# Attention with a null token and a mixture of experts on one core: values in 32-column tiles, spreading copies at other places, odd queries' transposes ahead of the values

## The chip, the cores and the metric

The kernel runs on one core of a Trainium2 chip. The metric is the device time of one execution in microseconds (us): 2250.44 us is the median of three runs of the kernel before (2248.3 to 2253.66).

## The reference

All data are float32; x is 4 batches of 1024 rows of 512. The first layer is attention with 16 query heads of 64 and a single key and value head. A null token (one key, one value, one bias per head) stands in front of the 1024 keys. The mask is causal, and a relative bias comes from a small network.

```
xn = ln(x, g_norm); q = (xn @ Wq) in 16 heads; k, v = xn @ Wkv
k, v = null token in front of k, v;  q = l2norm(q) * q_scale;  k = l2norm(k) * k_scale
sim = q @ k^T * 8 + bias;  causal mask;  attn = softmax(sim)
x = x + ln((attn @ v) @ Wout, g_out)
```

The second layer is a mixture of 8 experts, two per row, beside shared experts. The change doesn't touch it.

## The kernel before, in words

A short set-up makes the bias table and the weights. Attention then goes batch by batch (4 of them), and the expert layer follows (`moe.tensor` and its like). Within a batch there are 8 **pairs** of heads (n), and 4 **windows** of two pairs each (d = 0 to 3, `windows` on each engine, L685, L1039 and L1412). Between two batches stands a stage with the output projection (`Y`, L1015).

A pair has ten **fills** (`FILLS`, L174), so a window has 20. A fill takes one or two tiles of 128 keys against up to 512 queries, for both heads. It goes through four steps:

- `scores` (L850, TensorE): keys times queries, one head on each half of the array's rows, into psS.
- `exp` (L573, ScalarE): E = exp of psS.
- `weigh` (L1247, VectorE): E times the exponentiated bias EB.
- `values` (L874) and `sums` (L892, TensorE): E against V into bank 0 of psV, with 64 columns of the array to a head, and E against the mask into bank 1, with four tiles of 32 columns. A tile of the sums takes every other block of 64 queries of one head, so that 512 sums lie in 256 columns.

Fills 0 and 3 of a pair begin an accumulation: the null token's share comes first, into the values by one matmul of 512 columns (L870) and into the sums by two of 256 (L884). Fills 0 to 2 end the first half of the queries, fills 3 to 9 the second.

When a half is done, VectorE copies the values out (`ev`, L1255) and ScalarE the sums (`den`, L579). The reciprocal is made by ScalarE (`r0`, L584 and L585) and VectorE (`rr`, L1259 and L1261). Then **spreading copies** (`rx0` and `rx1`, L595, four ScalarE copies each) bring the reciprocals from 32-row blocks to all 64 rows of a head, and `norm` (L1269, VectorE) multiplies the values by them.

Each window also makes the next window's queries: projections (`Qa`, `Qb`, L915), squares (`sq`, L606), their sums (`red`, L1275), roots (`y`, L611), scaling (`qn`, L1283), transposes for the window's odd pair (`TQo`) and the next even pair (`TQe`, L934) and high and low parts (`hi`, L620, and `lo`, L1290). The null token's weights follow: `pz` (L1297), `nexp` (L624), `pn` (L1305), transposes `NT` (L944), `eh` (L631) and `el` (L1311). In the last window of a batch (d = 3) the next batch's input (`T`, L961; `xh`, `xl`, `kv`, L971; `kvc`, L1345) takes the place of the queries.

The order on each engine is written out by hand. A window runs 10 iterations `it`, with two fills in each. TensorE makes the scores of fills 2it and 2it+1, the values of the two fills before, then their sums. ScalarE makes `exp`, VectorE `weigh`. Every other step has a slot, named by `it` and "pre", "mid" or "end", in the tables PE_*, ACT_* and DVE_* (L193 to L225). On TensorE "pre" is behind the scores, "mid" between the values of the two fills, "end" behind the sums. On the other engines the three slots stand before, between and behind the two `exp` or `weigh`. The number behind a step's name in ACT_D and DVE_D is a half of a pair, counted from the window's first; -1 and -2 are the two halves that the window before left over.

```
                    for it in range(10):
                        scores(F)
                        scores(F + 1)
                        beside(table, it, "pre", steps)
                        if d or it:
                            values(F - 2)
```

Of the kernel before, what the change touches and what calls it, by code (L numbers as in the profile page):

```python
# [197 lines left out]
PE_X = {(1, "pre"): (("T", 0),), (1, "mid"): (("TQo", 0),), (2, "mid"): (("TQo", 1),), (3, "mid"): (("T", 1),), (3, "end"): (("T", 2),),  # L198
        (4, "mid"): (("T", 3),), (4, "end"): (("kv", 0),), (5, "end"): (("T", 4),), (6, "pre"): (("T", 5),), (6, "mid"): (("T", 6),),
        (6, "end"): (("T", 7),), (7, "mid"): (("kv", 1),), (8, "pre"): (("kv", 2),), (8, "end"): (("Qa", 0),), (9, "mid"): (("Qb", 0),)}  # L200
ACT_N = {(0, "mid"): (("eh", 0),), (0, "end"): (("eh", 1),)}
# [59 lines left out]
def attention(nc, a, sb, dr, sem, psum, out):  # L261
# [94 lines left out]
    with block_ctx as block:  # L356
# [150 lines left out]
        def _(act):  # L507
# [177 lines left out]
            def windows(b, more):  # L685
                for d in range(4):
# [1594 lines left out]
```

## Time and profile before

| | before |
|---|---|
| median of 3 runs | 2250.44 us |
| profiled execution | 2250.2 us |
| its span, first to last instruction | 2248.5 us |
| TensorE busy | 2068.8 us (92%) |
| VectorE busy | 1260.7 us (56%) |
| ScalarE busy | 1036.3 us (46%) |
| mean granted clock of TensorE | 0.961 |

The windows lie between 152 and 1447 us of the span; a window of d = 1 or 2 takes some 65.4 us. PE is TensorE, DVE VectorE, ACT ScalarE, PEld a weight load. A row of the profile names the engine and the line. In the names, "x" and a number counts hardware instructions; a float32 matmul of the program is two of them. A shape such as 128*64 is rows by columns of the array in use. "Idle before" is how long the engine had nothing to do, and behind the arrow stands what ended that.

### The profile page before, as it was taken

The numbers are of one execution on the slowest core, as the hardware profiler recorded it, in microseconds if no ns is written. First come the engines' busy times: TensorE is split into PE (matmuls) and PEld (weight loads), VectorE is DVE, ScalarE is ACT, GpSimd is POOL, SyncE is SP. The second block draws the span as 40 slices with busy tenths as digits, with TensorE's granted clock in tenths as the row PEclk, the third lists the DMA queues.
The fourth block names the chain that finished last, engine by engine and source line by source line (L and its number), as shares of the span: only waits on it lengthen the run. The fifth ranks groups of instructions, "written<-read, shape, count | busy, mean of one in ns | idle before, by whom it ended". The sixth has DMA issues, their size and how long they took to land.

```text
span 2248.5 us, 36356 instructions
## 1 busy us (share of the span) xinstructions
PE 2068.8 (92%) x13358; PEld 1340.2 (60%) x13359; DVE 1260.7 (56%) x2577; ACT 1036.3 (46%) x1932; POOL 153.6 (7%) x219
## 2 busy tenths in 40 slices
PE   4679998999999899999999999898879999999898
PEld 2465555685655686555686555477754444444676
DVE  7756677566667666667566666764322222222367
ACT  3336776536667535777535766721112222222111
POOL 0000000000000000000000000003710000000454
PEclk9779999999999999999999999999989999999999
DMA  5152011134111034111035102148952222222586
GB/s 168 58 171 87 21 57 57 54 110 129 57 57 57 20 117 155 57 57 53 15 118 165 57 20 95 38 159 304 382 178 90 93 84 93 93 85 92 166 278 220
DMA packets 149601, 245.63 MB, mean 109 GB/s; under 512 B 19392, under 2 KB 69184, under 8 KB 147408
## 3 DMA queue, kind: packets, MB, share of 16 engines
q1 hardware_dynamic: 127472, 196.41, 26.4%
q0 software_dynamic: 10240, 33.56, 4.2%
q10 hardware_dynamic: 11744, 13.67, 1.8%
q8 instruction: 97, 1.59, 0.3%
q14 instruction: 48, 0.39, 0.1%
HBM read 155.45 MB, written 88.15 MB: 108 GB/s over the span
## 4 chain that ended last, share of the span: by engine, by line
PE 74%; DVE 10%; ACT 6%; issue 5%; DMA 4%; POOL 0%; SPq 0%; ACTq 0%; DVEq 0%; POOLq 0%
PE psS L2029 11%; PE psV L874 10%; PE psS L850 8%; PE psQ L915 8%; PE psS L1015 6%; PE psT L2053 5%; PE psV L892 5%; PE psS L1972 4%; ACT rs L595 2%; PE psV L1015 2%; ACT E L573 2%; DMA xres<-x_rows 2%; PE psV L2017 1%; PE psQ L971 1%; PE psV L884 1%
## 5 line engine op out<-in xcount | busy, mean ns | idle before, releaser
L1247 DVE TENSOR_TENSOR E<-E,EB 128x1024 f32<-128x1024 f32 (+3 forms) x384 | 359.9, 955 | 192.8 <-ACT E L573 191.7
L573 ACT ACTIVATE E<-psS,negc 128x1024 f32<-128x1024 f32 (+1 forms) x320 | 328.1, 1026 | 116.4 <-PE psS L850 112.8
L874 PE MATMUL psV<-E,V 128*64 128x512 f32 (+3 forms) x1536 | 305.9, 514 | 4.0 <-DVE E L1247 4.0
L850 PE MATMUL psS<-QT,KT 64*128 64x512 f32 (+3 forms) x2304 | 266.6, 367 | 29.2 <-ACT E L573 29.2
L2029 PE MATMUL psS<-wgu,xeT 128*128 x576 | 259.5, 593 | 0.0
L850 PEld LDWEIGHTS psS<-QT,KT 64*128 64x128 f32 x2304 | 189.7, 191 | 83.9 <-ACT E L573 41.4
L595 ACT ACTIVATE rs<-den 32x256 f32<-32x256 f32 x512 | 211.9, 414 | 31.1 <-DVE den L1261 25.0
L915 PE MATMUL psQ<-Wst,xnTh 128*128 128x256 f32 x896 | 178.7, 298 | 4.9 <-issue 4.1
L2187 DVE TENSOR_TENSOR lh<-psS,lh 128x256 f32<-128x256 f32 x72 | 30.6, 425 | 243.2 <-ACT lh L1924 243.2
L874 PEld LDWEIGHTS psV<-E,V 128*64 128x64 f32 x1536 | 91.1, 140 | 126.2 <-issue 101.9
L2029 PEld LDWEIGHTS psS<-wgu,xeT 128*128 128x128 f32 x576 | 104.3, 191 | 103.7 <-issue 103.6
L892 PE MATMUL psV<-E,V 128*32 128x256 f32 (+3 forms) x3072 | 165.1, 333 | 0.0
L915 PEld LDWEIGHTS psQ<-Wst,xnTh 128*128 128x128 f32 x896 | 140.1, 193 | 32.1 <-issue 24.2
L892 PEld LDWEIGHTS psV<-E,V 128*32 128x32 f32 x3072 | 75.7, 109 | 106.6 <-issue 77.3
L2053 PE MATMUL psT<-wd,heT 128*128 x288 | 136.7, 597 | 0.9 <-issue 0.9
L1924 ACT ACTIVATE lh<-psS 128x256 f32<-128x256 f32 x72 | 27.7, 384 | 222.1 <-PE psS L2029 222.1
L915 PE MATMUL psQ<-Wst,xnTl 128*128 128x256 f32 x448 | 127.0, 284 | 0.0
L1806 POOL MEMSET upper<- 128x128 f32 x1 | 0.2, 205 | 1442.0 <-PE psV L892 1442.0
L1015 PE MATMUL psS<-Woh,AOh 128*128 128x512 f32 x192 | 80.9, 421 | 11.0 <-DVE AOl L1382 11.0
L1255 DVE COPY AO<-psV 128x512 f32<-128x512 f32 x64 | 44.1, 690 | 75.9 <-PE psV L892 75.5
L915 PEld LDWEIGHTS psQ<-Wst,xnTl 128*128 128x128 f32 x448 | 86.3, 193 | 0.0
L1931 ACT ACTIVATE yo<-psT 128x512 f32<-128x512 f32 x72 | 43.0, 597 | 93.1 <-PE psT L2053 93.1
(320 smaller groups left out, 3416.7 us busy)
## 6 DMA issues: line engine op xcount, KB each, us to landing
EB<-bias_rows SPq DMA_DIRECT2D x32, 1024.0 KB, 6.1
sorted_rows<-zero SPq DMA_DIRECT2D x4, 4608.0 KB, 22.5
xe<-sorted_rows SPq DMA_DIRECT2D x72, 256.0 KB, 2.7
expert_rows<-yo SPq DMA_DIRECT2D x72, 256.0 KB, 2.0
Wst<-wq_parts SPq DMA_DIRECT2D x16, 1024.0 KB, 8.4
xtok<-in_x SPq DMA_DIRECT2D x8, 1024.0 KB, 9.4
xt<-in_x SPq DMA_DIRECT2D x32, 256.0 KB, 2.9
x_rows<-y SPq DMA_DIRECT2D x32, 256.0 KB, 2.0
```

The lines of the kernel that those rows point to most:

```text
L573: act.activation(E[:, F % 4, :, 0:w], psS[F % 2][:, :, 0:w], ACT.Exp, bias=sb["negc"][:]).then_inc(e["exp_made"], 1)
L595: ins = act.activation(blocks(rs0[to:to + QD, 512 * (m % 2):512 * (m % 2 + 1)], x), rc[at:at + QD, m % 2].rearrange("p (n q) -> p n q", q= ...
L850: ins = pe.matmul(psS[F % 2][:, h, at:at + w], KT[rows, ks, j * P:(j + 1) * P], QT[rows, n % 2, qs, q:q + w], start=(s == 0), stop=(s == 2))
L874: pe.matmul(psV[DH * h:DH * (h + 1), 0, q - 512 * c:q - 512 * c + w], V3[:, j, 0:DH], E[:, F % 4, h, at:at + w], start=False, stop=(f + 1 ...
L892: ins = pe.matmul(psV[rows, 1, to:to + w // 2].rearrange("p (n q) -> p n q", q=DH), V3[:, j, DH:DH + QD], blocks(E[:, F % 4, h, at:at + w] ...
L915: ins = pe.matmul(q_bank(X)[:, 256 * i:256 * (i + 1)], xn_hl[x][:, k, t * P:(t + 1) * P], Wst[buf][:, w, k], start=(k + s == 0), stop=(k = ...
L1015: ins = pe.matmul(y_bank(t), (AOh, AOl)[x][:, t % 2, g], (sb["Woh"], sb["Wol"])[w][:, g], start=(g + s == 0), stop=(g == 7 and s == 2))
L1247: ins = dve.tensor_tensor(E[:, F % 4, :, at:at + w], E[:, F % 4, :, at:at + w], EB[n % 2][:, :, q - P * j:q - P * j + w], ALU.mult)
L1255: dve.tensor_copy(AO[:, n % 8, 512 * c:512 * (c + 1)], psV[:, 0]).then_inc(e["ev_made"], 1)
L1972: ins = pe.matmul(ps.rearrange("p (u t) -> p u t", t=P), sgu[w_][:, k, at_ + q * P:at_ + (q + 1) * P], x[:, x_, :, k], start=(k + s == 0), ...
L2029: ins = pe.matmul(G[u], xeT[:, u, k, :], wgu[:, bass.ds(x, 1), k, :].rearrange("p a n -> p (a n)"), start=(k == 0), stop=(k == KD - 1))
L2053: ins = pe.matmul(Y[1], heT[:, u, k, :], wd[:, bass.ds(x, 1), k, :].rearrange("p a n -> p (a n)"), start=(k == 0), stop=(k == MD // P - 1))
```

## The change

- `values` splits each head's 64 columns into two tiles of 32, so that it uses the array as `sums` does, with twice as many matmuls.
- The null token's two matmuls for the sums move from `sums` to `values`, behind its matmul for the values. The wait for `den` moves with them.
- In TensorE's tables, `TQo 0` goes from the middle of iteration 1 to in front of its values, and `T 1`, `T 3`, `T 6` and `Qb 0` of the window d = 3 leave the middle of an iteration too.
- The spreading copies of a window's third half (`rx` 2) go from iteration 9 to iteration 1 of the next window (there as half -2), but for d = 3, which keeps them, in iterations 8 and 9 (ACT_L). Those of half -1 go from iterations 2 and 3 to both ends of iteration 3. `r0`, `rr` and `norm` move with them.
- Between batches the last half's spreading copies and `norm` go behind the first steps of the output projection.

```diff
-PE_Q = {(1, "pre"): (("Qa", 0),), (1, "mid"): (("TQo", 0),), (2, "mid"): (("TQo", 1), ("Qb", 0)), (3, "end"): (("Qa", 1),),
+PE_Q = {(1, "pre"): (("TQo", 0), ("Qa", 0)), (2, "mid"): (("TQo", 1), ("Qb", 0)), (3, "end"): (("Qa", 1),),
...
-PE_X = {(1, "pre"): (("T", 0),), (1, "mid"): (("TQo", 0),), (2, "mid"): (("TQo", 1),), (3, "mid"): (("T", 1),), (3, "end"): (("T", 2),),
...
+PE_X = {(1, "pre"): (("T", 0), ("TQo", 0)), (2, "mid"): (("TQo", 1),), (3, "pre"): (("T", 1),), (3, "end"): (("T", 2),),
+        (4, "pre"): (("T", 3),), (4, "end"): (("kv", 0),), (5, "end"): (("T", 4),), (6, "pre"): (("T", 5), ("T", 6)),
+        (6, "end"): (("T", 7),), (7, "mid"): (("kv", 1),), (8, "pre"): (("kv", 2),), (8, "end"): (("Qa", 0),), (9, "end"): (("Qb", 0),)}
...
-ACT_D = {(0, "end"): (("den", -1),), (1, "mid"): (("r0", -1),), (1, "end"): (("hi_o", 0),), (2, "mid"): (("den", 0), ("rx0", -1)),
-         (2, "end"): (("hi_o", 1),), (3, "pre"): (("rx1", -1),), (3, "mid"): (("r0", 0),), (4, "mid"): (("rx0", 0),), (5, "mid"): (("rx1", 0),),
-         (5, "end"): (("den", 1),), (6, "mid"): (("r0", 1),), (7, "mid"): (("den", 2), ("rx0", 1)), (8, "pre"): (("rx1", 1),),
-         (8, "mid"): (("r0", 2),), (9, "pre"): (("rx0", 2),), (9, "mid"): (("rx1", 2),)}
+ACT_D = {(0, "end"): (("den", -1),), (1, "pre"): (("rx0", -2),), (1, "mid"): (("r0", -1),), (1, "end"): (("rx1", -2), ("hi_o", 0)),
+         (2, "mid"): (("den", 0),), (2, "end"): (("hi_o", 1),), (3, "pre"): (("rx0", -1),), (3, "mid"): (("r0", 0),), (3, "end"): (("rx1", -1),),
+         (4, "mid"): (("rx0", 0),), (5, "mid"): (("rx1", 0),), (5, "end"): (("den", 1),), (6, "mid"): (("r0", 1),),
+         (7, "pre"): (("rx0", 1),), (7, "mid"): (("den", 2), ("rx1", 1)), (7, "end"): (("r0", 2),)}
+ACT_L = {(8, "mid"): (("rx0", 2),), (9, "pre"): (("rx1", 2),)}
...
-         (2, "end"): (("lo_o", 1),), (3, "end"): (("norm", -1), ("rr", 0)), (5, "end"): (("ev", 1), ("norm", 0)), (6, "end"): (("rr", 1),),
-         (7, "pre"): (("ev", 2),), (8, "mid"): (("norm", 1),), (8, "end"): (("rr", 2),), (9, "end"): (("norm", 2),)}
+         (2, "end"): (("norm", -2), ("lo_o", 1)), (3, "end"): (("rr", 0),), (4, "pre"): (("norm", -1),), (5, "end"): (("ev", 1), ("norm", 0)),
+         (6, "end"): (("rr", 1),), (7, "pre"): (("ev", 2),), (8, "pre"): (("rr", 2), ("norm", 1))}
+DVE_L = {(9, "mid"): (("norm", 2),)}
...
                     pe.matmul(psV[:, 0], sel[:, 3 * (n % 2)], cols, start=True, stop=False, skip_group_check=True)
+                    pe.wait_ge(e["den_made"], 2 * n + c)
+                    for x in range(2):
+                        pe.matmul(psV[:, 1, 0:256].rearrange("p (n q) -> p n q", q=DH), sel[:, 3 * (n % 2) + 1 + x],
+                                  blocks(cols, x), start=(x == 0), stop=False, skip_group_check=True)
                 for j, c, at in FILLS[f]:
                     q, w = span(j, c)
                     for h in range(2):
-                        pe.matmul(psV[DH * h:DH * (h + 1), 0, q - 512 * c:q - 512 * c + w], V3[:, j, 0:DH],
-                                  E[:, F % 4, h, at:at + w], start=False, stop=(f + 1 in ENDS), skip_group_check=True)
+                        for x in range(2):
+                            rows = slice(DH * h + QD * x, DH * h + QD * (x + 1))
+                            pe.matmul(psV[rows, 0, q - 512 * c:q - 512 * c + w], V3[:, j, QD * x:QD * (x + 1)],
+                                      E[:, F % 4, h, at:at + w], start=False, stop=(f + 1 in ENDS), skip_group_check=True)
...
                 r0(16 * b + 15)
-                for part in range(2):
-                    rx(16 * b + 15, part)
...
+                    if i < 2:
+                        rx(16 * b + 15, i)
```

Three places show what moves. The first is TensorE in iteration 1 of the window d = 2 of batch 1, from the end of `Qa 0` to the next scores. Of before:

```order
L915 MATMUL psQ<-Wst_63,xnTl 128x256
L870 MATMUL psV<-eT,sel 128x512
L874 MATMUL psV<-E,V_84 64x512 x2
L934 MATMUL psT<-ident,qn 128x128 x4
L874 MATMUL psV<-E,V_84 64x384 x2
L874 MATMUL psV<-E,V_84 64x128 x2
L884 MATMUL psV<-eT,sel 128x256 x2
L892 MATMUL psV<-E,V_84 32x256 x4
L892 MATMUL psV<-E,V_84 32x192 x4
L892 MATMUL psV<-E,V_84 32x64 x4
L850 MATMUL psS<-QT,KT 128x512 x12
```

Of the change (lines are two to eight later):

```order
L917 MATMUL psQ<-Wst_63,xnTl 128x256
L872 MATMUL psV<-eT,sel 128x512
L875 MATMUL psV<-eT,sel 128x256 x2
L882 MATMUL psV<-E,V_84 32x512 x4
L882 MATMUL psV<-E,V_84 32x384 x4
L882 MATMUL psV<-E,V_84 32x128 x4
L894 MATMUL psV<-E,V_84 32x256 x4
L894 MATMUL psV<-E,V_84 32x192 x4
L894 MATMUL psV<-E,V_84 32x64 x4
L852 MATMUL psS<-QT,KT 128x512 x12
```

The first number is the rows of psV that a matmul writes, so the columns of the array that it uses. The whole-array matmuls of the null token now stand together, the transposes (L934) have gone ahead of `Qa 0`, and values and sums follow each other with the same shape of tile.

The second place is ScalarE from the squares `sq 3` in iteration 8 of the window d = 1 to the first `exp` of the next window. Of before:

```order
L606 ACTIVATE qn<-psQ 128x512
L611 ACTIVATE small<-small 128x8
L612 ACTIVATE small<-small 128x8
L595 ACTIVATE rs_88<-den 32x4x64 x4
L573 ACTIVATE E<-psS,negc 128x1024
L624 ACTIVATE small<-small,negc 128x32
L595 ACTIVATE rs_88<-den 32x4x64 x4
L573 ACTIVATE E<-psS,negc 128x2x256
L620 ACTIVATE QT<-psT 128x512
L573 ACTIVATE E<-psS,negc 128x1024
```

Of the change:

```order
L608 ACTIVATE qn<-psQ 128x512
L613 ACTIVATE small<-small 128x8
L614 ACTIVATE small<-small 128x8
L575 ACTIVATE E<-psS,negc 128x1024
L626 ACTIVATE small<-small,negc 128x32
L575 ACTIVATE E<-psS,negc 128x2x256
L622 ACTIVATE QT<-psT 128x512
L575 ACTIVATE E<-psS,negc 128x1024
```

The eight spreading copies have left the two places in front of iteration 9's `exp`.

The third place is ScalarE in iteration 1 of the next window, from `den` of the half -1 to the first `exp` of iteration 2. Of before:

```order
L579 ACTIVATE den<-psV 128x256
L573 ACTIVATE E<-psS,negc 128x2x256
L584 ACTIVATE den<-den 128x256
L585 ACTIVATE den<-den 128x256
L573 ACTIVATE E<-psS,negc 128x1024
L620 ACTIVATE QT<-psT 128x512
L573 ACTIVATE E<-psS,negc 128x1024
```

Of the change:

```order
L581 ACTIVATE den<-psV 128x256
L597 ACTIVATE rs_88<-den 32x4x64 x4
L575 ACTIVATE E<-psS,negc 128x2x256
L586 ACTIVATE den<-den 128x256
L587 ACTIVATE den<-den 128x256
L575 ACTIVATE E<-psS,negc 128x1024
L597 ACTIVATE rs_88<-den 32x4x64 x4
L622 ACTIVATE QT<-psT 128x512
L575 ACTIVATE E<-psS,negc 128x1024
```

The same eight copies now stand in front of iteration 1's first `exp` and behind its second.

## Rows read from the trace of the kernel before

**Rows 1.** The page, part 1: busy time of each engine and share of the span.

```profile
PE 2068.8 (92%) x13358; PEld 1340.2 (60%) x13359; DVE 1260.7 (56%) x2577; ACT 1036.3 (46%) x1932; POOL 153.6 (7%) x219
```

**Rows 2.** Stretches: length, busy PE, PEld, DVE, ACT, POOL (instructions); clock, DMA share, GB/s.

```profile
558.30:623.70 65.40, 62.57 (x564) 38.02 (x564) 42.72 (x76) 45.69 (x86) 0.00 (x0) 0.97 0.15 49
689.20:765.00 75.80, 69.92 (x603) 43.11 (x606) 49.83 (x87) 49.12 (x90) 0.00 (x0) 0.95 0.12 42
1378.60:1447.00 68.40, 56.13 (x496) 28.17 (x496) 44.03 (x58) 51.24 (x86) 0.35 (x2) 0.93 0.15 51
```

**Rows 3.** Chain of waits, batch 1, d = 2, iterations 2, 3: start, us, what.

```profile
642.68 0.59 PE psT L934 x4
643.27 1.44 PE psQ L915 x12
644.70 0.23 PE psV L870
644.93 1.01 PE psV L874 x4
645.94 0.43 PE psV L884 x2
646.37 0.57 PE psV L892 x8
646.94 1.59 PE psS L850 x12
648.53 1.87 PE psV L874 x8
650.40 1.00 PE psV L892 x16
651.40 1.62 PE psQ L915 x12
```

**Rows 4.** Timeline, batch 1, from d = 1 to d = 2: start, us, instruction, [idle before].

```profile
620.85 1.70 ACT L595 ACTIVATE rs<-den 32x256 f32<-32x256 f32 x4 [0.34 <-DVE den L1261]
...
622.34 0.20 DVE L1297 TENSOR_TENSOR small<-small 128x32 f32<-128x32 f32 x1
...
622.69 0.66 PE L934 MATMUL psT<-ident,qn 128*128 128x128 f32 x4
...
623.72 1.29 DVE L1247 TENSOR_TENSOR E<-E,EB 128x768 f32<-128x768 f32 x2 [1.19 <-ACT E L573]
623.74 0.96 PE L850 MATMUL psS<-QT,KT 64*128 64x512 f32 x6 [0.40 <-ACT E L573]
623.92 1.69 ACT L595 ACTIVATE rs<-den 32x256 f32<-32x256 f32 x4
...
626.36 0.69 DVE L1247 TENSOR_TENSOR E<-E,EB 128x512 f32<-128x512 f32 x1 [1.34 <-ACT E L573]
626.38 1.32 PE L850 MATMUL psS<-QT,KT 64*128 64x384 f32 x12 [1.67 <-ACT E L573]
...
626.97 0.19 DVE L1305 TENSOR_TENSOR small<-small,enull 128x32 f32<-128x32 f32 x1
627.07 0.68 DVE L1290 TENSOR_TENSOR QT<-psT,QT 128x512 fp32r<-128x512 f32 x1
...
634.22 0.47 PE L915 MATMUL psQ<-Wst,xnTh 128*128 128x256 f32 x2 [0.63 <-issue]
```

**Rows 5.** The 3.42 us behind that stall (columns of rows 2).

```profile
627.04:630.46 3.42, 3.27 (x20) 1.76 (x18) 2.45 (x5) 1.47 (x3) 0.00 (x0) 0.50 0.59 159
```

**Rows 6.** Who waited for whom, TensorE: us in total, times, longest.

```profile
PE psS L850 <- ACT E L573: 29.2, 29, 2.6
...
PE psS L1015 <- DVE AOl L1382: 11.0, 4, 3.7
...
PE psQ L961 <- DVE kvs L1345: 6.5, 3, 2.2
```

**Rows 7.** The page, part 5: weight loads of the sums (busy, mean ns of one).

```profile
L892 PEld LDWEIGHTS psV<-E,V 128*32 128x32 f32 x3072 | 75.7, 109 | 106.6 <-issue 77.3
```

More of the change, by code:

```diff
@@ L194 @@
 PE_TAIL = {(0, "pre"): (("T1", 6),), (0, "mid"): (("T1", 7), ("lg", 6)), (0, "end"): (("lg", 7),)}
-PE_Q = {(1, "pre"): (("Qa", 0),), (1, "mid"): (("TQo", 0),), (2, "mid"): (("TQo", 1), ("Qb", 0)), (3, "end"): (("Qa", 1),),
+PE_Q = {(1, "pre"): (("TQo", 0), ("Qa", 0)), (2, "mid"): (("TQo", 1), ("Qb", 0)), (3, "end"): (("Qa", 1),),
         (4, "end"): (("Qb", 1),), (5, "end"): (("Qa", 2),), (6, "pre"): (("Qb", 2),), (7, "mid"): (("Qa", 3),),
         (8, "end"): (("TQe", 0), ("Qb", 3)), (9, "end"): (("TQe", 1),)}
-PE_X = {(1, "pre"): (("T", 0),), (1, "mid"): (("TQo", 0),), (2, "mid"): (("TQo", 1),), (3, "mid"): (("T", 1),), (3, "end"): (("T", 2),),
-        (4, "mid"): (("T", 3),), (4, "end"): (("kv", 0),), (5, "end"): (("T", 4),), (6, "pre"): (("T", 5),), (6, "mid"): (("T", 6),),
-        (6, "end"): (("T", 7),), (7, "mid"): (("kv", 1),), (8, "pre"): (("kv", 2),), (8, "end"): (("Qa", 0),), (9, "mid"): (("Qb", 0),)}
+PE_X = {(1, "pre"): (("T", 0), ("TQo", 0)), (2, "mid"): (("TQo", 1),), (3, "pre"): (("T", 1),), (3, "end"): (("T", 2),),
+        (4, "pre"): (("T", 3),), (4, "end"): (("kv", 0),), (5, "end"): (("T", 4),), (6, "pre"): (("T", 5), ("T", 6)),
+        (6, "end"): (("T", 7),), (7, "mid"): (("kv", 1),), (8, "pre"): (("kv", 2),), (8, "end"): (("Qa", 0),), (9, "end"): (("Qb", 0),)}
@@ L693, in windows @@
                     head = (ACT_TAIL if b else {}) if d == 0 else ACT_N
-                    table = together(head, ACT_Q, ACT_D) if d < 3 else together(head, ACT_D)
+                    table = together(head, ACT_Q, ACT_D) if d < 3 else together(head, ACT_D, ACT_L)
                     if d < 3:
@@ L873, in values @@
                     for h in range(2):
-                        pe.matmul(psV[DH * h:DH * (h + 1), 0, q - 512 * c:q - 512 * c + w], V3[:, j, 0:DH],
-                                  E[:, F % 4, h, at:at + w], start=False, stop=(f + 1 in ENDS), skip_group_check=True)
+                        for x in range(2):
+                            rows = slice(DH * h + QD * x, DH * h + QD * (x + 1))
+                            pe.matmul(psV[rows, 0, q - 512 * c:q - 512 * c + w], V3[:, j, QD * x:QD * (x + 1)],
+                                      E[:, F % 4, h, at:at + w], start=False, stop=(f + 1 in ENDS), skip_group_check=True)
             def sums(F):
-                n, f = divmod(F, NF)
-                if f in (0, 3):
-                    pe.wait_ge(e["den_made"], 2 * n + f // 3)
-                    cols = eT[:, 512 * (f // 3):512 * (f // 3 + 1)]
-                    for x in range(2):
-                        pe.matmul(psV[:, 1, 0:256].rearrange("p (n q) -> p n q", q=DH), sel[:, 3 * (n % 2) + 1 + x],
-                                  blocks(cols, x), start=(x == 0), stop=False, skip_group_check=True)
+                f = F % NF
                 for j, c, at in FILLS[f]:
@@ L1421, in windows @@
                     head = (DVE_TAIL if b else {}) if d == 0 else DVE_N
-                    table = together(head, DVE_Q, DVE_D) if d < 3 else together(head, DVE_D)
+                    table = together(head, DVE_Q, DVE_D) if d < 3 else together(head, DVE_D, DVE_L)
                     if d < 3:
@@ L1539, in _ @@
                 rr(16 * b + 15)
-                norm(16 * b + 15)
                 if more:
@@ L1546, in _ @@
                     std(b, i)
+                    if i == 2:
+                        norm(16 * b + 15)
                     if i + 2 < NT:
```

## The prediction

> **What bounds the kernel now.** I read the busy times first: TensorE works 92% of the span, VectorE 56%, ScalarE 46% [rows 1]. That is a mean over stages, so the next view is the table of stretches. A window of d = 1 takes 65.40 us with TensorE busy for 62.57. The window d = 3 takes 75.80 with 69.92, and the last of all 68.40 with 56.13, where TensorE is plainly not alone in setting the pace [rows 2]. So a window with d from 0 to 2 is TensorE's, but for some 2.8 us.
>
> Next comes what TensorE's own time consists of, in the chain of waits. Eight instructions of the values take 1.87 us and four take 1.01. Four more cost 0.86, so a block of values carries a fixed 0.15. For the sums 16 take 1.00 and eight 0.57, so 0.43 for eight and a fixed 0.14. The null token's two matmuls for the sums take 0.43 between the values and the sums. Projections of the same width take 1.44/12 = 0.12 each behind transposes, so 0.19 of the 0.43 is fixed. The projections themselves take 1.62 behind the sums, and 1.44 behind transposes, which use the array as they do: 0.18 less [rows 3]. Each fixed part stands where the shape of the tiles changes. That is what the change does away with.
>
> Last I read the border between two windows, in the timeline. ScalarE makes four spreading copies in 1.70 us and four in 1.69, each time just ahead of an `exp`. The new window's scores wait 0.40 and then 1.67 us for those `exp` [rows 4]. The 3.42 us from 627.04 on are granted 0.50 of the clock (1.2 GHz), and TensorE is busy for 3.27 of them [rows 5]. Another 0.63 us go at the projections, which wait for the null token's weights [rows 4]. Scores wait 29.2 us in all for `exp` [rows 6]; most of it is this stall, at the 12 borders inside the batches.
>
> **Values and null token: blocks that go.** In the windows with d from 0 to 2 the order holds 12 blocks of values where d = 0 and 13 where d = 1 or 2, so 4 x 12 + 8 x 13 = 152 in the four batches. In the change each is one block with the sums behind it, which keeps its own fixed 0.14. That saves 152 x 0.15 = 22.8 us. The null token's pair for the sums now follows its matmul for the values, of the same shape: 48 pairs x 0.19 = 9.1 us. `TQo 0` no longer splits a block, and takes the start from `Qa 0`: 12 x 0.18 = 2.2 us. Together **34.1 us**, nothing of it hidden, as TensorE is the bound there. The bounds are 34.1 and, if the fixed part of the values stays, 11.3.
>
> The columns that stream stay the same: two tiles at once with 64 columns become four with 32. No row shows 512 columns in four tiles. Eight instructions of the sums (two passes of four tiles, 256 columns) take 0.43, thus 0.86 for 512; four of the values (two passes of two tiles, 512 columns) take 0.86 too [rows 3]. I take the same pace.
>
> The number of weight loads does change. The values will issue as many as the sums, 3072, and half of them, 1536, are new. A load of 32 columns takes 109 ns [rows 7]. Sixteen loads are 1.74 us, and the sums' sixteen take 1.00 us with all their matmuls [rows 3], so loads lie beside each other and beside matmuls. I cost the new ones at nothing. If this cover went, each would cost up to 0.109 us.
>
> The Trainium skill says otherwise ("TensorE: Matmul & The Clock Gate", Part 3: Packing small matmuls): a weight load runs beside matmuls in flight only when it is in another group of rows, and all these tiles use all the rows. By that rule 1536 loads would stand on the path, some 167 us by the trace's own duration, and the sum would come out slower; the sums' rows speak against it.
>
> The wait for `den` now stands ahead of the values, and behind it those and the sums. ScalarE's `den` has been put no later. Where TensorE gets to fill 3, a transpose and a projection (0.59 + 1.44) lie between the end of the half and this wait [rows 3]. I cost it at nothing. In the last window no projection covers it.
>
> **Spreading copies: the border.** Without them the first scores' 0.40 and 1.67 go. What is late next is `NT`, which waits for `pn` and `lo`. Counted on VectorE from the end of `pz` at 622.54: weighing 1.29 and 0.69, `pn` 0.19, `lo` 0.68, which gives 625.39. TensorE ends its transposes at 623.35, and two fills of scores (1.59) bring it to 624.94 [rows 3, 4]. So a wait of 0.45 takes their place; with the links between engines I take 0.65. The stall of some 2 us gone, I expect full clock, so the 3.27 us of work at 0.50 shrink by 1.6. With `NT` that much earlier, and `TQo 0` in front of `Qa 0`, the 0.63 goes too. So a border gives 0.40 + 1.67 + 1.6 + 0.63 - 0.65 = 3.65; I take 3.5. Eight borders lead into windows with d = 1 or 2: **28 us**. The bounds are 0 (the copies stop TensorE in iteration 1 instead) and 8 x 4.3 = 34 (no new wait).
>
> The copies themselves aren't gone: 3.39 us of ScalarE stand in iteration 1 now. In these windows TensorE has over 6 us of its own there (scores, `TQo 0`, `Qa 0`, values, sums), which covers them.
>
> **Windows d = 3.** In batches 0 to 2 the same border would give 3.5, and 17 blocks of values and four null pairs 17 x 0.15 + 4 x 0.19 = 3.3. But up to `T 5`, which waits 2.2 us for `kvs` each time [rows 6], VectorE and ScalarE set the pace, and this window gets 3.39 us of copies more in iteration 1, in front of the parts that VectorE waits for. So I take 3.5 + 3.3 - 3.4 = 3.4, three times: **10 us** (bounds 0 and 20).
>
> **Between batches.** `Y` waits 3.7 us at the longest, 11.0 in four times, for VectorE's low parts [rows 6]. Four copies of 1.69 no longer stand ahead of the window's last `exp`, so what VectorE does behind it starts up to 1.7 earlier. The last half's copies, now inside the projection stage, hold up a square by a few tenths. I take 1.0, three times: **3 us** (bounds 0 and 5).
>
> **Last window.** TensorE waits there anyway [rows 2], ScalarE gets 3.4 us more, and the border gives 3.5: nothing (bounds -3 and 5). Set-up and experts are the same.
>
> **Sum.** 34 + 28 + 10 + 3 = 75. The profiled execution took 2250.2 us (span 2248.5), the median of the runs is 0.24 above it. 2250.2 - 75 = **2175 us**.
>
> **Rivals.**
> - *The copies only change places (2202 us).* `exp` of iteration 1's two fills comes up to 3.39 us later, the scores of iteration 2 wait, and the eight borders give back 8 x 3.39 = 27. For it: ScalarE also has the null token's parts, `den` and `r0` there. Against: at the old place TensorE had nothing else to do, and here it has. Chance 0.17.
> - *The fixed part stays (2198 us).* If the 0.15 belongs to another bank of psV rather than to another shape of tile, 22.8 us come back. For it: both change at once, from values to sums. Against: transposes and projections show 0.18 less without a change of shape, in different banks [rows 3]. Chance 0.10.
> - *Slower: the loads come into the open.* 1536 new loads x 0.109 = 167 us [rows 7] would give 2250.2 - 75 + 167 = 2342. It decides from 75/1536 = 0.049 us per load. Against: the sums [rows 3]. Chance 0.05. The skill's rule on groups of rows, above, is this case.
> - *The change does nothing measurable*, since gains and new waits cancel: 2250. Chance 0.02.
>
> **How the numbers follow.** The forecast has the remaining 0.66. Its own ends are 2159 (no new wait at the borders, 6 less, and the windows d = 3 in full, 10 less) and 2192 (half of the borders' 28 and a third of the d = 3 windows' 10 lost). To hold the time 8 times in 10 the range must take in the second rival and most of the first, so it reaches from **2158 to 2212**. A measurement of this kernel tells 0.2% (4.5 us) from no change. Faster holds the forecast and the first two rivals, 0.93; same 0.02; slower 0.05.
>
> **What would show each step.** In the profile after: no idle time of over 0.2 us ahead of the scores at a border, and no stretch at 0.50 of the clock behind it; values and sums in one block, sixteen and sixteen instructions in some 2.7 us (2.87 now [rows 3]); the null token's three matmuls within 0.5 us; a wait of `NT` of about 0.65; a window d = 1 or 2 in some 59 us. I am wrong if four tiles with 512 columns take clearly more than 0.43 us a pass, or if scores wait in iterations 1 to 3 for an `exp` behind the copies.

## The result, and the profile after

| | before | after |
|---|---|---|
| median of the runs | 2249.43 us (4 runs, 2248.3 to 2253.66) | 2164.16 us (4 runs, 2161.27 to 2165.95) |
| ratio, 95% interval | | 0.9616 [0.9599, 0.9634] |
| profiled execution, its span | 2250.2, 2248.5 us | 2165.95, 2164.2 us |
| mean granted clock of TensorE | 0.961 | 0.968 |

The change gains 85.3 us; 75 were forecast, and the time lies within the range. I begin with the engines and the stretches, as ahead of the prediction. Line numbers are those of the changed kernel: scores L852, values L882, sums L894, `exp` L575, spreading copies L597. The page after, part 1, which answers to [rows 1]:

```profile
PE 2007.4 (93%) x14894; PEld 1345.1 (62%) x14895; DVE 1258.8 (58%) x2577; ACT 1030.0 (48%) x1932; POOL 153.7 (7%) x219
```

Stretches of the kernel after, batch 1's windows d = 1 and 3, the last window, and the 6.2 us behind a border (columns of [rows 2]):

```profile
533.40:592.30 58.90, 58.27 (x663) 38.23 (x662) 42.74 (x77) 45.56 (x86) 0.00 (x0) 1.00 0.16 55
651.40:725.10 73.70, 66.64 (x707) 43.63 (x707) 50.92 (x92) 51.05 (x95) 0.00 (x0) 0.95 0.12 44
1298.60:1360.70 62.10, 51.88 (x618) 29.31 (x618) 45.66 (x61) 52.93 (x91) 0.91 (x3) 1.00 0.19 68
592.30:598.50 6.20, 6.07 (x87) 4.27 (x86) 4.58 (x9) 5.01 (x8) 0.00 (x0) 1.00 0.56 151
```

A window d = 1 now takes 58.90 us where it took 65.40 [rows 2], and TensorE is idle for 0.6 of them. VectorE and ScalarE do as much as before. Behind the border the clock is granted in full, where it was 0.50 [rows 5].

The same border in the timeline, which answers to [rows 4]:

```profile
591.39 0.19 DVE L1299 TENSOR_TENSOR small<-small 128x32 f32<-128x32 f32 x1
591.50 1.89 DVE L1249 TENSOR_TENSOR E<-E,EB 128x768 f32<-128x768 f32 x3
...
592.28 1.78 PE L852 MATMUL psS<-QT,KT 64*128 64x512 f32 x18
...
593.30 0.18 DVE L1307 TENSOR_TENSOR small<-small,enull 128x32 f32<-128x32 f32 x1
593.40 0.68 DVE L1292 TENSOR_TENSOR QT<-psT,QT 128x512 fp32r<-128x512 f32 x1
...
594.19 0.60 PE L946 MATMUL psT<-ident,small 128*4 128x128 f32 x4
...
598.80 0.63 PE L936 MATMUL psT<-ident,qn 128*128 128x128 f32 x4 [0.18 <-ACT eT L634]
...
598.96 1.68 ACT L597 ACTIVATE rs<-den 32x256 f32<-32x256 f32 x4
...
599.72 0.47 PE L917 MATMUL psQ<-Wst,xnTh 128*128 128x256 f32 x2 [0.30 <-issue]
```

All 18 matmuls of the scores run in one piece; the waits of 0.40 and 1.67 are gone. `NT` (L946) follows 0.13 behind their end (592.28 + 1.78), and what is left are 0.18 ahead of `TQo 0` and 0.30 ahead of `Qa 0`. The copies stand behind them, in iteration 1. The blocks, in the chain of waits (start, us, what):

```profile
609.21 0.24 PE psV L875 x2
609.44 0.99 PE psV L882 x8
610.44 0.43 PE psV L894 x8
610.87 1.58 PE psS L852 x12
612.45 1.85 PE psV L882 x16
614.31 0.86 PE psV L894 x16
```

Values and sums of one iteration take 1.85 + 0.86 = 2.71 us (2.87 in [rows 3]); the sums, which now follow tiles of their own shape, lost the 0.14, and the values kept 1.85 of 1.87. Further, the null token's pair takes 0.24 instead of 0.43. Who waited for whom on TensorE, which answers to [rows 6]:

```profile
PE psS L1017 <- DVE AOl L1384: 7.9, 4, 2.3
PE psV L872 <- issue: 7.0, 5, 1.7
PE psQ L963 <- DVE kvs L1347: 6.5, 3, 2.2
...
PE psS L852 <- ACT E L575: 4.3, 7, 1.1
```

The scores wait 4.3 us in all for `exp`, where they waited 29.2. Nearly new is the second row: in the windows d = 3 the null token's values (L872) wait 1.7 us each time, where they waited 0.27 before.

### The profile page after: what moved, and what is told of

Its sections match the earlier page's. It is cut to its first block, busy times and chain, and to the rows that moved or that the text cites. A ratio compares the mean times of both kernels' runs of the same rounds, so it can differ in the third digit from the quotient of the medians.

```text
span 2164.2 us, 39428 instructions
## 1 busy us (share of the span) xinstructions
PE 2007.4 (93%) x14894; PEld 1345.1 (62%) x14895; DVE 1258.8 (58%) x2577; ACT 1030.0 (48%) x1932; POOL 153.7 (7%) x219
## 4 chain that ended last, share of the span: by engine, by line
PE 75%; DVE 12%; ACT 5%; issue 4%; DMA 3%; POOL 0%; SPq 0%; ACTq 0%; DVEq 0%; POOLq 0%
PE psS L2032 11%; PE psV L882 9%; PE psS L852 8%; PE psQ L917 8%; PE psS L1017 6%; PE psT L2056 6%; PE psS L1975 5%; PE psV L894 4%; PE psV L1017 2%; PE psV L2020 1%; ACT E L575 1%; DVE E L1249 1%; PE psQ L973 1%; PE psT L936 1%; DMA xres<-x_rows 1%
## 5 line engine op out<-in xcount | busy, mean ns | idle before, releaser
L575 ACT ACTIVATE E<-psS,negc 128x1024 f32<-128x1024 f32 (+1 forms) x320 | 326.5, 1025 | 79.0 <-PE psS L852 74.3
L882 PE MATMUL psV<-E,V 128*32 128x512 f32 (+3 forms) x3072 | 291.1, 497 | 1.9 <-DVE E L1249 1.8
L852 PE MATMUL psS<-QT,KT 64*128 64x512 f32 (+3 forms) x2304 | 264.1, 363 | 4.5 <-ACT E L575 4.3
L852 PEld LDWEIGHTS psS<-QT,KT 64*128 64x128 f32 x2304 | 187.5, 188 | 59.1 <-issue 20.9
L597 ACT ACTIVATE rs<-den 32x256 f32<-32x256 f32 x512 | 211.5, 413 | 13.1 <-DVE den L1263 7.0
L894 PE MATMUL psV<-E,V 128*32 128x256 f32 (+3 forms) x3072 | 160.4, 326 | 0.0
L882 PEld LDWEIGHTS psV<-E,V 128*32 128x32 f32 x3072 | 79.3, 110 | 126.5 <-issue 98.7
L894 PEld LDWEIGHTS psV<-E,V 128*32 128x32 f32 x3072 | 94.4, 110 | 89.5 <-issue 57.7
L1871 ACT ACTIVATE lh<-psS 128x512 f32<-128x512 f32 x32 | 19.1, 597 | 149.6 <-PE psS L1975 148.5
L1975 PE MATMUL psS<-near,sguh 128*128 128x512 f32 x256 | 84.4, 408 | 5.9 <-DVE lh L2159 5.9
```

The source lines that it names most:

```text
L575: act.activation(E[:, F % 4, :, 0:w], psS[F % 2][:, :, 0:w], ACT.Exp, bias=sb["negc"][:]).then_inc(e["exp_made"], 1)
L597: ins = act.activation(blocks(rs0[to:to + QD, 512 * (m % 2):512 * (m % 2 + 1)], x), rc[at:at + QD, m % 2].rearrange("p (n q) -> p n q", q= ...
L852: ins = pe.matmul(psS[F % 2][:, h, at:at + w], KT[rows, ks, j * P:(j + 1) * P], QT[rows, n % 2, qs, q:q + w], start=(s == 0), stop=(s == 2))
L882: pe.matmul(psV[rows, 0, q - 512 * c:q - 512 * c + w], V3[:, j, QD * x:QD * (x + 1)], E[:, F % 4, h, at:at + w], start=False, stop=(f + 1 ...
L894: ins = pe.matmul(psV[rows, 1, to:to + w // 2].rearrange("p (n q) -> p n q", q=DH), V3[:, j, DH:DH + QD], blocks(E[:, F % 4, h, at:at + w] ...
L1975: ins = pe.matmul(ps.rearrange("p (u t) -> p u t", t=P), sgu[w_][:, k, at_ + q * P:at_ + (q + 1) * P], x[:, x_, :, k], start=(k + s == 0), ...
```

## The experiments

All were timed against the kernel before on the same chip (medians of it 2248.45 to 2249.87 us). Two tables gather what they show. The first divides each profiled span, by the first scores of windows and iterations; "stage" is iteration 9 of a window d = 3 with the stage behind it, and "rest" the set-up, the last iteration and the experts.

| kernel | d = 0 (4) | d = 1, 2 (8) | d = 3, its 0 to 8 (3) | stage (3) | last window, its 0 to 8 | rest | median us |
|---|---|---|---|---|---|---|---|
| before | 250.8 | 524.9 | 210.6 | 239.8 | 55.4 | 966.9 | 2249.43 |
| tiles alone | 247.6 | 515.5 | 208.1 | 238.1 | 54.9 | 968.7 | 2235.59 |
| copies alone | 250.4 | 495.1 | 198.2 | 227.3 | 50.3 | 962.2 | 2197.86 |
| old copies | 241.6 | 503.3 | 205.6 | 240.0 | 53.2 | 967.2 | 2213.01 |
| null in sums | 245.6 | 483.2 | 203.9 | 230.3 | 50.4 | 961.7 | 2176.85 |
| values 64 | 244.8 | 483.1 | 199.9 | 228.7 | 50.2 | 965.5 | 2172.54 |
| old transposes | 241.5 | 479.2 | 197.5 | 231.8 | 51.7 | 965.9 | 2167.78 |
| the change | 240.6 | 473.5 | 201.4 | 231.8 | 49.2 | 967.7 | 2164.16 |
| three moves | 242.1 | 473.4 | 191.7 | 230.3 | 49.0 | 969.4 | 2153.33 |
| six moves | 239.0 | 473.5 | 185.2 | 230.3 | 49.0 | 960.2 | 2141.34 |

The second has the median length of each iteration in the eight windows d = 1 and 2:

| it | 0 | 1 | 2 | 3 | 4 | 5 | 6 | 7 | 8 | 9 |
|---|---|---|---|---|---|---|---|---|---|---|
| before | 8.78 | 7.71 | 6.79 | 6.08 | 5.90 | 5.57 | 6.52 | 6.40 | 6.48 | 5.34 |
| tiles alone | 7.69 | 8.33 | 6.62 | 5.94 | 5.76 | 5.41 | 6.66 | 6.23 | 6.33 | 5.34 |
| old copies | 8.23 | 7.21 | 6.28 | 6.17 | 5.76 | 5.44 | 6.36 | 5.90 | 6.32 | 5.34 |
| null in sums | 4.95 | 7.60 | 6.62 | 5.94 | 5.76 | 5.41 | 6.66 | 6.23 | 6.32 | 4.72 |
| values 64 | 4.95 | 7.27 | 6.60 | 6.08 | 5.90 | 5.57 | 6.33 | 6.19 | 6.47 | 4.87 |
| old transposes | 4.96 | 8.00 | 6.29 | 5.93 | 5.76 | 5.41 | 6.32 | 5.89 | 6.32 | 4.72 |
| the change | 4.96 | 7.28 | 6.28 | 5.92 | 5.76 | 5.41 | 6.33 | 5.90 | 6.32 | 4.72 |

**Tiles alone.** The kernel before with the values in tiles of 32 columns:

```
+                        for x in range(2):
+                            rows = slice(DH * h + QD * x, DH * h + QD * (x + 1))
+                            pe.matmul(psV[rows, 0, ...], V3[:, j, QD * x:QD * (x + 1)], ...)
```

> The kernel before, with the values alone cut into tiles of 32 columns; the null token's sums still stand between the values and the sums, and all copies and transposes are where they were. My theory (the fixed 0.15 us belongs to the shape of the tiles): of the 152 blocks of the windows d = 0 to 2, 48 are still cut in two by the null token's pair, so 104 x 0.15 = 15.6 us go there, and up to 3 x 13 x 0.15 = 5.9 in the windows d = 3: 2227 to 2234 us. Rival 'bank': values and sums still lie in different banks, nothing goes: 2249. Rival 'loads': 1536 new weight loads come into the open, up to 167 us slower; any time above 2251 speaks for it.

Measured 2235.59 us, 0.9944 [0.9931, 0.9958]. It is 0.6% faster, clear of its interval, so "bank" and "loads" fall, but the gain, 2248.45 - 2235.59 = 12.9 us, is under the 15.6 to 21.5 that I expected. By the second table the iterations 2 to 5, 7 and 8 are 0.14 to 0.17 shorter. Iteration 9 stands in front of the stall and stays. Iteration 6 is 0.14 longer. The null token's pair is not the reason: it takes 0.43 there as before. The scores are, 1.51 us instead of 1.36: the weight loads of their second fill wait for an `exp` that stands behind four spreading copies. So here TensorE, now quicker, meets ScalarE (batch 1, d = 2; timeline, and the pair in the chain of waits):

```profile
655.85 1.12 ACT L573 ACTIVATE E<-psS,negc 128x1024 f32<-128x1024 f32 x1
657.02 0.53 PEld L850 LDWEIGHTS psS<-QT,KT 64*128 64x128 f32 x6 [0.21 <-ACT E L573]
```

```profile
661.68 0.43 PE psV L886 x2
```

**Values 64.** The changed kernel with the old tiles of the values (the lines above taken back).

> The changed kernel, with the values alone back in tiles of 64 columns. My theory (shape): every block of values gets its fixed part back, 152 x 0.15 = 22.8 us in the windows d = 0 to 2, and between 0 and 3 x 17 x 0.15 = 7.6 in the windows d = 3, which wait for other engines too: 2187 to 2195 us, against 2164 for the change. Rival 'bank': no difference, 2164. Rival 'loads': 1536 loads fewer, so faster than 2164.

Measured 2172.54 us, 0.9671 [0.9655, 0.9687]: slower than the change by 8.4, under what I expected. The fixed part is there, of the size I had given it. The chain of waits of this kernel:

```profile
620.98 1.87 PE psV L880 x8
622.85 1.00 PE psV L892 x16
```

2.87 us again, though the null token's pair stays joined and the bank is the same as in the change: shape, not bank. By the second table each of the iterations 2 to 5 and 7 to 9 is 0.15 longer for every block in it (two in 2 and 7). But iterations 0, 1 and 6 are not longer at all: TensorE waits there behind a border (0 and 1), and in 6 its scores took 1.35 us where the change's, which wait for `exp` as in the run with the tiles alone, take 1.50. So nine of a window's twelve blocks count. In the windows d = 3, which wait for other engines, nothing shows (199.9 against 201.4, with two stretches of 3.4 us at half clock against four). The windows d = 0 to 2 lose 4.2 + 9.6 = 13.8 us; the whole program loses less, at a mean clock of 0.973 in its profile against 0.968.

**Null in sums.** The changed kernel with the null token's pair of matmuls moved back into `sums`:

```
-                    pe.wait_ge(e["den_made"], 2 * n + c)
-                    for x in range(2):
-                        pe.matmul(psV[:, 1, 0:256]..., sel[:, 3 * (n % 2) + 1 + x], blocks(cols, x), ...)
```

> The changed kernel, with the null token's two matmuls for the sums back between the values and the sums. My theory: 48 blocks are cut again and pay 0.15 for the second start of 32-column tiles and 0.19 for the second start of full tiles, 16.3 us, and up to 12 x 0.34 = 4.1 in the windows d = 3: 2180 to 2185 us. Rival: the place of the null token's pair is worth nothing, since its matmuls run beside the others: 2164.

Measured 2176.85 us, 0.9695 [0.9678, 0.9712], 12.7 over the change. The chain of waits:

```profile
609.96 1.86 PE psV L878 x24
611.82 0.43 PE psV L888 x2
612.25 1.00 PE psV L896 x24
```

Against the change the pair costs 0.19 more and the sums 0.14 more, and iterations 1, 2, 6 and 7 are each 0.32 to 0.34 longer: the 0.34 of the expectation. In the windows d = 0 to 2 that is 5.0 + 9.7 = 14.7 us. The whole program lost less, since the column "rest", where nothing was edited, is 6.0 shorter in this profile, at a mean clock of 0.970 against 0.968.

**Old copies.** The changed kernel with ACT_D, DVE_D and the stage as before (`rx0 2` and `rx1 2` again in iteration 9, ahead of the last `exp`):

```
-ACT_D = {..., (1, "pre"): (("rx0", -2),), ..., (1, "end"): (("rx1", -2), ("hi_o", 0)), ...
+ACT_D = {..., (1, "end"): (("hi_o", 0),), ..., (9, "pre"): (("rx0", 2),), (9, "mid"): (("rx1", 2),)}
```

> The changed kernel, with ScalarE's spreading copies and the VectorE steps that go with them (rr, norm) where they were before, in the windows and in the stage between batches; tiles, null token's sums and transposes stay as changed. My theory: the stall at the borders comes back, 8 x 3.5 = 28 us into windows d = 1 and 2, and with it what the move gave in the windows d = 3, between the batches and in the last window, 10 to 18 us: 2202 to 2210. In its profile the scores at a border wait for exp again, and the clock falls to half behind it. Rival: with shorter blocks of values TensorE would have met the copies elsewhere anyway, and the move gave little of its own: 2164 to 2180.

Measured 2213.01 us, 0.9848 [0.9833, 0.9863]: 48.9 us over the change, 29.8 of them in the windows d = 1 and 2. A wait of TensorE, then the border into batch 1's window d = 1 in its timeline, then the clock of the 3.41 us behind it (columns of [rows 2]):

```profile
PE psS L850 <- ACT E L573: 31.4, 31, 2.1
```

```profile
549.70 0.96 PE L850 MATMUL psS<-QT,KT 64*128 64x512 f32 x6 [0.55 <-ACT E L573]
552.34 1.54 PE L850 MATMUL psS<-QT,KT 64*128 64x384 f32 x12 [1.68 <-ACT E L573]
```

```profile
552.75:556.16 3.41, 3.41 (x24) 1.99 (x24) 2.70 (x5) 1.47 (x3) 0.00 (x0) 0.50 0.55 138
```

The stall comes back at every border, with the same tiles as the change; half clock behind it comes back at five of the eight. At the borders into the windows d = 2 of the batches 1 to 3 the same stall, 1.67 to 1.68 us, is followed by full clock. Batch 1's, then its windows d = 1 and 2:

```profile
615.16 1.08 PE L850 MATMUL psS<-QT,KT 64*128 64x384 f32 x12 [1.68 <-ACT E L573]
```

```profile
549.70:612.52 62.82, 60.11 (x660) 38.71 (x660) 42.53 (x77) 45.49 (x86) 0.00 (x0) 0.97 0.16 52
612.52:674.70 62.18, 58.74 (x660) 38.09 (x661) 45.37 (x86) 45.71 (x88) 0.00 (x0) 1.00 0.16 52
```

In the change these two windows take 58.87 and 59.14 us. So the old copies cost a window 3.0 us without the half clock and 4.0 with it (3.0 to 3.1 and 4.0 in the batches 1 to 3): the clock is some 0.9 us of it. The 3.0 are 0.6 ahead of the first scores (iteration 9), 2.2 in iteration 0 and 0.25 in iteration 3, where `Qa 1` now waits for VectorE.

**Copies alone**, the same edit the other way about, in the kernel before.

> The kernel before, with the copies and their VectorE steps alone moved as in the change. The complement of the run with the old copies, which cost 48.8 us against the change. My theory (the two parts have nothing to do with each other): 28 to 30 us at the eight borders, 12 in and behind the windows d = 3, a few more at the ends: 2200 to 2208. Rival: the copies need the shorter blocks of values, since the longer TensorE's iteration 1 is, the better it covers them, or the other way about; then the two parts don't add up, and the time lies outside 2196 to 2212.

Measured 2197.86 us (2185.3 to 2201.14), 0.9773 [0.9756, 0.979]: 51 us, beside 48.9. The move gives the same with the old tiles, within the noise. That the windows d = 1 and 2 give 29.8 us both ways to the tenth is chance: half clock follows all eight borders in the kernel before and five with the old copies. (The profiled execution was this kernel's shortest, with no half clock in the windows d = 3, between the batches or in the last window, so these columns are low in its row.)

**Old transposes.** The changed kernel with PE_Q and PE_X as before.

> The changed kernel, with TensorE's two tables of transposes and projections as they were before (TQo 0 between the values of an iteration, in the windows d = 3 T 1, T 3 and T 6 too). My theory: the block that TQo 0 cuts pays its 0.15 again and Qa 0 its own start of 0.18, 12 x 0.33 = 4 us, of which the 0.49 us that TensorE waits in that iteration now (0.19 and 0.30) hide some in 8 of the 12 windows; with up to 2 us for the three other transposes, which stand beside long waits: 2164 to 2171. Rival 'wait': without TQo 0 in front, Qa 0 stands for the 0.63 us again that it waited before, at 8 to 11 borders, 5 to 7 us more: 2170 to 2177.

Measured 2167.78 us, 0.9636 [0.9622, 0.965]: an interval that meets the change's. Iteration 1 is 0.72 longer in eight windows, and the chain of waits shows "wait", not the block, as its main reason:

```profile
602.19 1.12 issue
603.31 1.67 PE psQ L917 x12
```

Without `TQo 0` in front, `Qa 0` waits 1.12 us where the two steps wait 0.18 and 0.30 in the change. So `TQo 0` there fills a wait. The other moves, in the windows d = 3, gain nothing that shows: there the old places are 3.9 us faster in these profiles, 3.4 of it in batch 1's window, where the change has two stretches of 3.4 us at half clock and this run has none. The null token's values wait 1.14 us here and 1.73 in the change.

**Loads twice.** The changed kernel with each matmul of the values cut in two:

```
+                    for half in range(2):
+                        to, part = q - 512 * c + w // 2 * half, at + w // 2 * half
+                        ... psV[rows, 0, to:to + w // 2], ..., E[:, F % 4, h, part:part + w // 2] ...
```

> The changed kernel, with every matmul of the values cut into two of half the columns: the same columns in all, 3072 more matmuls and as many weight loads. My theory (loads of four tiles lie beside each other and beside matmuls): a half of 256 columns is what an instruction of the sums has, and those take 0.216 us for four; the shortest halves, 64 columns, are the sums' shortest too, at 0.056 for four: the same time within 0.2%, 2160 to 2169. Rival 'loads': each new load comes into the open with its 0.110 us, up to 338 us slower; a tenth of that would be 2198.

Measured 2167.13 us (2161.23 to 2168.53), 0.9634 [0.9617, 0.965]. The weight loads on its page, then a block in the chain of waits:

```profile
L884 PEld LDWEIGHTS psV<-E,V 128*32 128x32 f32 x6144 | 164.3, 110 | 102.3 <-issue 25.1
```

```profile
614.32 1.86 PE psV L884 x32
616.18 0.86 PE psV L896 x16
```

Twice the instructions, at the same 110 ns a load, take 1.86 us instead of 1.85. With 3072 more loads and matmuls the time is 3.0 us over the change, an interval that meets the change's; were it all their cost, it would be 1 ns each.

**Border into d = 3 old.** The changed kernel, in which the copies stay ahead of the last `exp` in the windows d = 2 alone:

```
+ACT_B = {(9, "pre"): (("rx0", 2),), (9, "mid"): (("rx1", 2),)}
+DVE_B = {(9, "end"): (("norm", 2),)}
+table = together(head, ACT_Q, ACT_D, ACT_B if d == 2 else {}) ...   # and no step -2 where d == 3
```

> The changed kernel, with the copies of the last half but one as before in the windows d = 2 alone, so that three borders, those into the windows d = 3, are the old ones, and iteration 1 of the windows d = 3 (and of the last one, four in all) has no copies in it. It tests the term of 10 us. The prediction's reasoning: a border gives 3.5 and ScalarE's 3.39 us of copies in iteration 1 take them back, so about 0.1 in a window, and the time stays at 2162 to 2166. Theory from the run with the old copies (there the windows d = 3 and the stages behind them lost 12.4 us in all): the copies in iteration 1 cost less than the border gives, so 2 to 3 us come back in each of three windows: 2170 to 2175, and in the profile the wait of the null values in iteration 2 is shorter than now (1.72) while the scores at the border wait for exp again.

Measured 2167.35 us, 0.9636 [0.9622, 0.965], between the two expectations and not to be told from the change. The border does stall:

```profile
981.40 1.86 PE L854 MATMUL psS<-QT,KT 64*128 64x384 f32 x12 [1.67 <-ACT E L577]
```

Iteration 0 of a window d = 3 takes 8.24 us (5.76 in the change), but iteration 2 takes 5.36 (6.81) and iteration 6 10.27 (10.78). Iterations 0 to 8 of the three windows take 200.9 us, 0.5 less than in the change. The last window loses 3.0 us and the windows d = 0 as much, and the rest, where nothing was edited, is 6 shorter. So my later theory falls and the prediction's reasoning holds: in these windows the copies take back what the border gives.

**Three moves.** Where they take it back is in the changed kernel's timeline at iterations 1 and 2 of batch 1's window d = 3, ScalarE, VectorE and TensorE in turn:

```profile
663.25 1.69 ACT L597 ACTIVATE rs<-den 32x256 f32<-32x256 f32 x4
664.96 0.60 ACT L622 ACTIVATE QT<-psT 128x512 fp32r<-128x512 f32 x1
```

```profile
665.59 0.69 DVE L1292 TENSOR_TENSOR QT<-psT,QT 128x512 fp32r<-128x512 f32 x1 [1.11 <-ACT QT L622]
666.20 0.42 DVE L1261 SCALAR_TENSOR_TENSOR den<-den 128x256 f32<-128x256 f32 x1
666.65 0.42 DVE L1263 SCALAR_TENSOR_TENSOR den<-den 128x256 f32<-128x256 f32 x1
666.99 0.68 DVE L1341 TENSOR_TENSOR xnTl<-psQ,xnTh 128x512 fp32r<-128x512 f32 x1
667.59 0.54 DVE L1335 TENSOR_SCALAR xtok<-xtok,small 128x512 f32<-128x512 f32 x1
```

```profile
668.83 0.47 PE L872 MATMUL psV<-eT,sel 128*128 128x512 f32 x1 [1.73 <-issue]
```

`hi_o 0` (L622) stands behind `rx1 -2`. For it waits `lo_o 0` (L1292), behind that stand `rr`, `xl 0` and `xn 2`, and only then comes the copy `ev 0`, for which the null token's values wait. So:

```
-(1, "end"): (("rx1", -2), ("hi_o", 0))            # ACT_D
+(1, "end"): (("hi_o", 0), ("rx1", -2))
-(5, "mid"): (("xn", 5), ("xn", 6)), (5, "end"): (("kvc", 0), ("xn", 7), ("xl", 4))   # DVE_X
+(5, "mid"): (("kvc", 0), ("xn", 5), ("xn", 6)), (5, "end"): (("xn", 7), ("xl", 4))
-(9, "mid"): (("xr", 0),)                          # DVE_E
+(9, "end"): (("xr", 0),)
```

> The changed kernel, with three steps moved to shorten the waits that are left in the windows d = 3: hi_o 0 ahead of rx1 -2 on ScalarE (in every window), kvc 0 ahead of ev 1 and norm 0 on VectorE (from the end of iteration 5 to its middle), and xr 0 from the middle of iteration 9 of the windows d = 2 to its end, behind pn and lo_e. My theory: in a window d = 3 the values' wait of 1.72 us in iteration 2, T 5's of 2.17 and most of NT's 0.92 go, some 4 us in three windows, and a part of the waits of the last one: 2148 to 2156. Rival: VectorE and ScalarE set the pace there, and what is taken from one wait comes back in the next: 2160 to 2165.

Measured 2153.33 us (2146.85 to 2157.65), 0.9567 [0.9551, 0.9583]: 10.8 under the change; the windows d = 3 are 9.7 shorter in the profile, 5.4 of it in batch 1's, which has lost both its stretches at half clock. `NT`'s wait fell from 0.92 us to 0.13 and the null values' from 1.72 to 0.82, but that of iteration 6 was handed on, from `kvs` to `xnTl`, and is as long as it was:

```profile
PE psT L963 <- DVE xnTl L1341: 6.4, 3, 2.1
```

**Six moves.** Three more, on VectorE and TensorE:

```
-(5, "end"): (("ev", 1), ("norm", 0))  and  (("xn", 7), ("xl", 4))
+(5, "end"): (("xl", 4),), (6, "pre"): (("ev", 1), ("norm", 0)) and (("xn", 7),)
-(1, "end"): (("xl", 0), ("xn", 2))
+(2, "pre"): (("xl", 0), ("xn", 2))                # behind ev 0
-(1, "pre"): (("T", 0), ("TQo", 0))
+(1, "pre"): (("TQo", 0), ("T", 0))
```

> The run with three moves, with three more in the windows d = 3: xl 4 ahead of ev 1, norm 0 and xn 7 (T 6 waits 2.12 us for it now); xl 0 and xn 2 behind ev 0 (the null values wait 0.82 for it); TQo 0 ahead of T 0 (T 0 waits 1.17 for el). My theory: some 1.5, 0.8 and 0.6 us in each of three windows go, 9 us, and up to 1.5 more in each where the clock falls to half behind the wait of iteration 6: 2140 to 2147, against 2153. Rival: the waits are only handed on, as VectorE's steps there are as many as before: 2150 to 2156.

Measured 2141.34 us (2138.96 to 2146.99), 0.9527 [0.951, 0.9543]: 22.8 us under the change, and the fastest of all. Not all of it is the moves' own: in the profile the windows d = 3 are 16.2 us shorter, now without half clock, and the rest of the program, where nothing was moved, 7.5, at a mean clock of 0.975 against 0.968. T 6's wait in the timeline:

```profile
684.61 0.63 PE L963 MATMUL psT<-ident,xtok 128*128 128x128 f32 x4 [0.47 <-DVE xnTl L1341]
```

2.1 us have become 0.47. Iterations 0 to 8 of a window d = 3 take 61.7 us (67.1 in the change, the mean of three), and 70.2 before.

## Why the prediction was right, point by point

By the first table (a block's part is before less old copies, the copies' part old copies less the change; taken through the copies alone the first two rows are 31.4 and 29.8):

| term | forecast | measured |
|---|---|---|
| blocks in the windows d = 0 to 2 | 34.1 | 30.8 |
| borders into d = 1 and 2 | 28 | 29.8 |
| windows d = 3, iterations 0 to 8 | 10 | 9.2 |
| between batches | 3 | 8.0 |
| last window, iterations 0 to 8 | 0 | 6.2 |
| the rest, with the border into d = 0 | 0 | 0.2 |
| sum of the profiled spans | 75 | 84.3 |

The sum is nearer than its parts: several were mis-sized, and the errors partly cancel.

**Blocks.** The mechanism and its unit prices held: 0.15 for a change of shape at a block of values, 0.33 for a null token's pair with the start it cuts, and no slower streaming in four tiles. The step "nothing of it hidden" failed: the values' shape gives 13.8 us in the run "values 64", not 22.8, since only nine of twelve blocks count; in iteration 6 the time goes to a wait for `exp`. `TQo 0` made up for a part of it. It was worth 479.2 - 473.5 = 5.7 us in eight windows, more than its 2.2, and by another way than the forecast's: it fills the wait of `Qa 0`. So 30.8 beside 34.1 is partly luck.

The Trainium skill ("TensorEngine Tiling (Array Packing)", Tiling Modes, Key Properties) says that changing the tiling mode, and not just the tile, drains the engine. It has no price for it. The runs agree so far as each change of shape has a price, 0.15 us at a block of values; what the engine does in that time no run shows.

**Loads.** This rival fell twice: 1536 more in the change, 3072 more in the experiment, and neither shows.

The rule that I weighed against the trace (the Trainium skill, "TensorE: Matmul & The Clock Gate", Part 3: Packing small matmuls) does not hold for these tiles, which differ in columns and use all rows. By it the experiment would have cost 3072 x 0.110 = 338 us more, and the measurement decides.

**Borders.** 29.8 / 8 = 3.7 each, where I took 3.5, but the parts were off in both directions. The clock's 1.6 was too much: the run with the old copies shows 0.9. There `NT` waits 0.39 us for other engines behind the stall at full clock and not at all at half, so a part of what the clock costs is time that TensorE would have waited. The term "- 0.65", the new wait of `NT`, was mis-sized too: TensorE waits 0.13 there. From the end of `pz` (591.39 + 0.19) to that of `lo` (593.40 + 0.68) VectorE takes 2.50 us, where I had added up 2.85; the instructions overlap a little, and the two fills of scores take 1.78, not 1.59. Against that, 0.48 are left at `TQo 0` and `Qa 0`, where I had put nothing. The rival "copies only change places" fell in these windows: no scores wait in their iterations 1 to 3.

**Windows d = 3.** 9.2 for 10, and one half of the inside is shown: with the old border, iteration 0 is 2.5 us longer and the iterations behind it give that back, so the border's gain is taken back, behind the copies in front of `hi_o 0`. The other half is not. I had put 9.9 on the blocks and next to nothing on the copies. Through the old copies the blocks give 5.0 and the copies 4.2; through the copies alone the copies give 12.4 and the blocks lose 3.2. The number of stretches of 3.4 us at half clock in these windows differs from profile to profile (six with the old copies, four in the change, none with the copies alone), so single profiles don't settle the shares, and that 9.2 came out near 10 is partly luck.

**Between batches.** This is the first of the two terms that were clearly off. `Y`'s wait fell from 3.7 us [rows 6] to 2.3, so 1.4 where I took 1.0. What I left out is the clock behind that wait; this stretch of the kernel before, and the one of the change that answers to it:

```profile
770.40:777.23 6.83, 5.51 (x13) 4.35 (x14) 5.69 (x13) 1.14 (x4) 0.00 (x0) 0.50 0.00 1
```

```profile
731.50:734.91 3.41, 3.41 (x10) 2.63 (x9) 2.30 (x9) 1.14 (x4) 0.00 (x0) 0.50 0.01 2
```

Half as long at half clock, worth 1.6 us for each stage: in the runs with three and six moves the stages with such a stretch of 3.41 us take 77.3 us and those without 75.7. I had counted the clock at the borders and nowhere else. No run moves this stage's copies alone, so how the gain divides between them and the window's end is not shown.

**Last window.** This is the second. I let ScalarE's 3.4 us of copies cancel the border's 3.5. But 4.0 came from the copies' move and 2.2 from the blocks. Much of the 4.0 must again be the clock: iterations 0 to 8 hold two stretches of 3.41 us at 0.50 in the kernel before and with the old copies, and none in the change (0.93 in [rows 2], 1.00 in the stretch after). At the 0.9 and 1.6 us that such a stretch cost above, I estimate 1.8 to 3.2. That the blocks count shows that TensorE waits there only at some places. Behind this window, the profiled execution takes 2.0 us longer than before.

## What to carry to other kernels

Count how often the shape of the array's tiles changes, and give neighbouring steps one shape: that costs more instructions and, here, no time. Look for what an engine does just ahead of the last instruction that another one waits for, and move it behind; the price of such a stall includes the clock behind it, where the clock falls. Where a stage waits for other engines, what a move gives is taken back until the next wait in the chain is moved too: six moves together gave 22.8 us, a part of it the clock's, and the first three less than half.

## What the runs showed of the hardware that was not expected

- Instructions of four 32-column tiles with as few as 64 columns each cost nothing over the columns that they stream: halving the pieces of the values changed a block by 0.01 us in 1.85, and 16 matmuls of 64 columns took 0.223 us where eight of 128 took 0.218.
- The clock fell to 0.50 behind waits of 1.7 to 2.3 us on TensorE, but not each time. With the old copies it did at five of eight borders with the same stall. What 3.41 us at 0.50 cost differed too: 0.9 us at a border, 1.6 between the batches. In the change the null values wait 1.72 or 1.73 us in all three windows d = 3; in one of them, batch 1's, this followed, and in the two others it didn't:

```profile
670.06:673.48 3.42, 3.42 (x24) 1.72 (x14) 3.39 (x6) 0.58 (x3) 0.00 (x0) 0.50 0.02 5
```

So one program's executions differ: with the copies alone five runs spread over 15.8 us, and the mean granted clock was 0.975 in the shortest and 0.968 in the longest.
